# All engine queues, loads and PSUM banks of a four-layer graph network ordered anew

### What is the reference?

```python
h = jnp.maximum(_layernorm(x), 0.0)
x = x + gnn0(h, adj)      # e = leaky_relu(sj + si + ab); T = A*exp(e) / rowsum
                          # relu(h@Wk0+b0 + (T@h)@Wk1+b1 + (T@T@h)@Wk2+b2)
h = jnp.maximum(_layernorm(x), 0.0)
x = x + gnn1(h, adj)      # Wh = h@W; e = leaky_relu(Wh1 + Wh2.T), masked by adj > 0.5,
                          # softmax, @ Wh, elu
h = jnp.maximum(_layernorm(x), 0.0)
x = x + gnn2(h, adj)      # three layers adj @ (y @ W) + b, relu after the first two
h = jnp.maximum(_layernorm(x), 0.0)
x = x + gnn3(h, mask, adj, adj)
# 8 heads of 64: softmax(q @ k.T * scale) * 0.33 + 0.33 * adj + 0.33 * exp(-adj), @ v, @ W_out + b_out
```

### What was edited?

No computation is changed. The order of calls in the queues of all five engines is new, the numbers in `BANK` are new throughout, and with them most extra bank waits of TensorE's list are gone: 308 conditions stand on the removed lines of that list and 121 on the added ones. The one semaphore of the two attention loads is split in two. The idle matmuls become 12 and ten single ones, each with a bank of its own. The new lists were made so that large operations of VectorE and of GpSimd that have all operands in SBUF don't fall together.

```diff
-    WARM_UP = 13
+    WARM_UP = 12
...
-            "SUP2": ((1, 4), (1, 5), (0, 4), (6, 7), (1, 5), (5, 6), (1, 3), (3, 6)),
+            "SUP2": ((2, 3), (0, 1), (5, 2), (0, 4), (4, 2), (4, 7), (6, 7), (2, 5)),
...
-            "warm": (0,),
+            "warm": (0, 1, 2, 2, 2, 3, 3, 3, 3, 1, 4),
...
             load_weight("k2")
+            load_x(2)
             load_weight("k1")
-            load_x(2)
             load_bias_rows()
             load_weight("k0")
...
             high_part("k2", D)
+            f_h0(1)
             attention0_hi()
-            f_h0(1)
             high_part("k1", D)
+            high_part("k0", D)
             f_sup2(1)
-            high_part("k0", D)
             f_row_logit(1)
...
# VectorE
             f_hops(2)
-            low_part("wk", INNER)
+            f_x1(2)
             f_wh_logits(1)
-            f_x1(2)
             f_transition(3)
+            f_h0_lo(4)
             f_maxima1(1)
...
# TensorE
-            def keep_clock(count):
+            def keep_clock(i, count, /, **after):
+                free(after)
+                if i == 1:
+                    pe.wait_ge(sem["const_set"], 1)
                 for _ in range(count):
-                    mm(bank("warm", 1), warm[:, 0:P], warm[:, :])
+                    mm(bank("warm", i), warm[:, 0:P], warm[:, :])
...
-            pe.wait_ge(sem["const_set"], 1)
-            keep_clock(WARM_UP)
-            pe.wait_ge(sem["const_set"], 3)
-            keep_clock(3)
+            keep_clock(1, WARM_UP)
             attention_constant()
-            keep_clock(1)
+            keep_clock(2, 1)
+            f_transpose0(1)
+            keep_clock(3, 1)
+            keep_clock(4, 1)
+            keep_clock(5, 1)
             attention0()
-            keep_clock(1)
-            f_transpose0(1)
-            keep_clock(3)
-            f_hop2_hi(1, att0=1)
+            keep_clock(6, 1)
+            keep_clock(7, 1)
+            keep_clock(8, 1)
+            f_hop2_hi(1)
             f_hop2_lo(1)
             biases(c0=1)
-            keep_clock(1)
             f_logits0(1)
+            f_hop1(1)
             f_transpose0(2)
-            f_hop1(1, sup2=1)
-            attention1(bias_rows=1)
-            f_trans_T(1, trans=1)
-            f_hop0(1, bias_rows=1)
+            attention1()
+            f_trans_T(1)
+            f_hop0(1)
...
             f_wh_lo(1)
-            f_logits1(1, agg1=2)
-            f_hop1(3, trans=2)
-            f_trans_T(3, sup2=3)
-            f_hop0(3, trans=3)
+            f_transpose0(4)
+            keep_clock(10, 1, x1=2)
+            keep_clock(11, 1)
+            f_logits1(1)
+            f_hop1(3)
+            f_trans_T(3)
+            f_hop2_hi(4, h0_lo=4)
```

More of the change, by code:

```diff
@@ L737, in _ @@
-            s_sup_b(1)
-            f_trans_T(5)
+            f_h0(6)
+            f_elu(2)
+            f_trans_T(5)
+            f_wh(3)
+            s_sup_b(1)
+            f_logits1(3)
+            f_h1(4)
+            f_apply2(2)
+            f_agg1(5)
             f_exp1(3)
-            f_h0(6)
-            f_agg1(5)
-            high_part("wout", D)
+            f_sup2(6)
+            f_zt(2)
+            f_row_logit(6)
             f_neg(3)
+            f_elu(3)
+            s_h3(1)
             f_wh(4)
-            f_elu(3)
@@ L776, in _ @@
-            f_h0(7)
-            s_sup_b(2)
-            s_exps(0, 1)
+            s_exps(1, 1)
+            relu_hi(1, 4)
+            relu(1, 4)
             relu_hi(2, 3)
-            relu_hi(1, 4)
+            f_sup2(7)
+            f_wh(5)
+            s_h3(2)
+            s_sup_a(4)
             relu(2, 3)
[L782 to L788, removed]
+            f_logits1(5)
@@ L803, in _ @@
-            f_neg(5)
             s_exps(0, 2)
             s_exps(2, 2)
-            relu_hi(2, 4)
-            relu(2, 4)
+            s_exps(3, 2)
+            s_exps(1, 2)
+            f_trans_T(7)
+            f_wh(6)
+            f_agg1(7)
+            f_exp_adj(4)
+            f_neg(5)
+            f_logits1(6)
+            s_h3(3)
+            f_elu(5)
             s_v(2)
[L809 to L812, removed]
+            f_h0(8)
+            f_exp1(6)
@@ L832, in _ @@
+            f_elu(6)
+            s_ot(0, 2)
+            s_ot(1, 2)
+            s_exps(0, 3)
+            s_exps(3, 3)
+            s_exps(1, 3)
+            f_sup2(8)
+            f_row_logit(8)
+            f_apply2(6)
+            f_zt(5)
+            s_exps(2, 3)
+            relu_hi(1, 5)
+            f_h1(7)
             s_v(3)
@@ L1252, in _ @@
+            f_h0_lo(6)
             f_maxima1(3)
-            f_stats2(2)
-            f_att1(3)
-            f_h0_lo(6)
-            f_wh_logits(4)
+            norm_shift(2, 2)
             s_x3(1)
             s_stats3(1)
-            norm_shift(2, 2)
+            f_h1_lo(4)
+            f_att1(3)
+            f_stats0(7)
+            f_cap(4)
+            f_zt_lo(2)
+            s_apply3(1)
             f_pos(3)
-            s_apply3(1)
+            f_wh_logits(4)
             f_x2(3)
-            f_cap(4)
+            f_hops(5)
@@ L1291, in _ @@
             s_max(2, 1)
+            s_max(3, 1)
             s_max(1, 1)
-            s_max(3, 1)
+            f_hops(6)
+            f_x1(6)
+            f_h1_lo(5)
+            y_lo(1, 3)
             s_rsum(2, 1)
-            f_hops(6)
+            f_zt_lo(4)
+            s_x3(2)
+            s_stats3(2)
+            s_rsum(1, 1)
             f_h0_lo(7)
-            f_x1(6)
-            s_probs(2, 1)
-            f_stats1(6)
-            s_x3(2)
-            f_wh_logits(5)
-            s_rsum(0, 1)
@@ L1303, in _ @@
-            s_stats3(2)
-            y_lo(1, 4)
+            s_apply3(2)
+            y_lo(1, 4)
+            f_cap(5)
+            f_wh_logits(5)
+            s_rsum(3, 1)
+            s_rsum(0, 1)
+            s_probs(1, 1)
+            f_stats1(6)
             s_probs(0, 1)
-            s_at(2, 1)
-            s_apply3(2)
-            s_rsum(1, 1)
+            s_probs(3, 1)
             y_lo(2, 3)
+            s_h3_lo(2)
             f_apply1(6)
-            s_probs(1, 1)
-            s_rsum(3, 1)
@@ L1313, in _ @@
-            s_at(0, 1)
-            s_h3_lo(2)
-            f_cap(5)
-            s_probs(3, 1)
-            f_transition(7)
-            f_h1_lo(6)
-            f_apply0(8)
-            s_k_23(2)
             s_at(1, 1)
             f_maxima1(5)
+            s_probs(2, 1)
             s_at(3, 1)
+            s_at(0, 1)
+            f_stats0(8)
+            f_h1_lo(6)
+            s_at(2, 1)
+            s_k_23(2)
+            f_transition(7)
+            f_apply0(8)
+            s_ot_lo(1, 1)
@@ L1340, in _ @@
+            s_rsum(0, 2)
+            s_max(1, 2)
+            s_rsum(2, 2)
+            s_x3(3)
+            y_lo(2, 4)
+            s_stats3(3)
+            s_probs(0, 2)
+            s_rsum(1, 2)
             s_rsum(3, 2)
+            f_wh_logits(6)
             s_apply3(3)
             f_cap(6)
+            s_probs(1, 2)
+            f_maxima1(6)
+            s_at(0, 2)
             f_pos(5)
-            s_rsum(0, 2)
-            s_probs(0, 2)
+            s_at(1, 2)
+            s_probs(2, 2)
@@ L1364, in _ @@
-            f_pos(6)
-            f_x2(6)
-            f_stats2(6)
-            s_ot_lo(1, 2)
-            s_ot_lo(0, 2)
-            s_max(2, 3)
-            s_max(3, 3)
-            s_max(0, 3)
-            s_x4(0, 2)
+            s_at(3, 2)
+            f_pos(6)
+            s_k_23(3)
+            f_h0_lo(8)
+            f_x2(6)
+            s_ot_lo(0, 2)
+            s_max(0, 3)
+            s_max(3, 3)
+            s_ot_lo(1, 2)
+            s_max(1, 3)
+            f_stats2(6)
+            s_rsum(3, 3)
@@ L1373, in _ @@
+            norm_shift(2, 6)
+            s_rsum(1, 3)
+            s_x4(1, 2)
+            s_rsum(0, 3)
+            f_apply1(7)
+            s_x4(0, 2)
+            s_max(2, 3)
+            f_zt_lo(5)
+            s_probs(1, 3)
+            s_probs(0, 3)
+            s_x3(4)
+            s_probs(3, 3)
+            f_h1_lo(7)
+            s_stats3(4)
+            y_lo(1, 5)
+            s_apply3(4)
+            s_at(3, 3)
+            s_at(0, 3)
             s_rsum(2, 3)
-            norm_shift(2, 6)
@@ L1406, in _ @@
+            s_max(1, 4)
+            y_lo(2, 5)
+            s_max(3, 4)
+            s_ot_lo(1, 3)
+            s_rsum(1, 4)
+            s_ot_lo(0, 3)
+            s_rsum(3, 4)
+            s_max(2, 4)
+            y_lo(1, 6)
+            s_max(0, 4)
+            s_probs(1, 4)
             s_x4(0, 3)
-            s_max(2, 4)
             s_x4(1, 3)
-            s_max(0, 4)
-            s_rsum(1, 4)
-            s_probs(1, 4)
+            s_rsum(0, 4)
             s_x3(5)
-            s_rsum(2, 4)
@@ L1434, in _ @@
             f_pos(7)
             f_x2(7)
+            s_rsum(2, 4)
             f_stats2(7)
-            s_k_23(5)
+            f_hops(8)
+            s_h3_lo(5)
+            s_probs(2, 4)
+            s_at(0, 4)
```

(263 more changed lines are left out.)

841 lines of the change are left out of this document (332 added, 509 removed), and 40 rows, old and new, of the table BANK.

### What does the profiler show before the change?

One profiled execution on the slowest core, in us unless ns is written; L12 is line 12 of the kernel. 1 busy time (PEld: TensorE's weight loads), 2 busy tenths in 40 slices (PEclk: granted clock), 3 DMA queues, 4 the chain that ended last, 5 costly groups with the idle time before them and its releaser, 6 DMA issues.

```text
span 298.1 us, 7304 instructions; the slowest of 8 cores (296.3 to 298.1 us)
## 1 busy us (share of the span) xinstructions
PE 291.0 (98%) x2433; PEld 269.8 (91%) x2433; DVE 244.1 (82%) x905; ACT 193.0 (65%) x630; POOL 72.5 (24%) x98
## 2 busy tenths in 40 slices
PE   8999899999999999999999999999999999999995
PEld 3698799999999999989999999999999999989895
DVE  2699899999989998898998626898997868648994
ACT  1546865789757884794659662955865785428671
POOL 2101112324461043023413041613120334400001
PEclk9999999999999999999999999999999999999999
DMA  5955451200010000020000000100000001100002
GB/s 138 287 160 146 62 166 35 56 18 20 0 40 0 2 18 3 4 70 2 18 3 36 2 0 2 54 2 0 8 31 2 0 2 38 36 2 0 2 3 71
DMA packets 14895, 11.49 MB, mean 39 GB/s; under 512 B 2949, under 2 KB 13962, under 8 KB 14858
## 3 DMA queue, kind: packets, MB, share of 16 engines
q1 hardware_dynamic: 14858, 11.03, 13.2%
HBM read 8.93 MB, written 2.10 MB: 37 GB/s over the span
## 4 chain that ended last, share of the span: by engine, by line
PE 87%; DVE 5%; DMA 3%; ACT 1%; issue 1%; POOL 1%; SPq 1%; DVEq 0%; ACTq 0%
PE ps L1561 77%; PE ps L1864 5%; PE ps L1575 3%; DMA x<-x 3%; POOL rstd L365 1%; DVE stats L943 1%; DVE hn L956 1%; PE ps L1732 1%; PE ps L1693 1%; ACT area_a L664 1%; PE ps L1671 1%; DVE ot_lo L1165 0%; DVE h_lo L967 0%; SPq L266 0%; DVE edge L1015 0%
## 5 line engine op out<-in xcount | busy, mean ns | idle before, releaser
L365 POOL TENSOR_TENSOR rstd<-veps,expo 128x2 f32<-128x2 f32 x32 | 25.3, 791 | 107.7 <-DVE veps L951 107.6
L664 ACT ACTIVATE area_a<-ps,row_max 128x128 f32<-128x128 f32 x128 | 45.5, 404 | 8.4 <-DVE row_max L1143 8.4
L1143 DVE CUSTOM_DVE_ANT_0 ps<-penalty,ps 128x128 f32<-128x128 f32 x128 | 32.4, 325 | 2.0 <-PE ps L1561 2.0
L664 ACT ACTIVATION_READ_ACCUMULATOR area_a<-ps,row_max 128x1 f32 x128 | 31.1, 244 | 0.0
L943 DVE BATCH_NORM_STATS2 stats<-x 128x6 f32<-128x256 f32 x64 | 23.8, 413 | 4.5 <-DMA x<-x 4.3
L1561 PE MATMUL ps<-k_lo,h_hi 128*128 128x256 f32 (+1 forms) x96 | 27.0, 292 | 0.1
L404 POOL TENSOR_TENSOR x_biased<-x,bias_rows 128x512 f32<-128x512 f32 x8 | 10.6, 1323 | 63.7 <-DVE x L1174 48.4
L1561 PE MATMUL ps<-k_hi,h_hi 128*128 128x256 f32 (+1 forms) x96 | 26.1, 282 | 0.0
L1160 DVE TENSOR_TENSOR area_b<-ps,bias_T 128x512 f32<-128x512 f32 x32 | 21.3, 683 | 3.9 <-PE ps L1864 3.7
L1561 PE MATMUL ps<-k_hi,h_lo 128*128 128x256 f32 (+1 forms) x96 | 24.2, 294 | 0.0
L1153 DVE TENSOR_TENSOR area_a<-area_a,inv_exps 128x512 f32<-128x512 f32 x32 | 22.0, 690 | 0.3
(11 more groups left out here) (167 smaller groups left out, 929.5 us busy)
## 6 DMA issues: line engine op xcount, KB each, us to landing
x<-x SPq DMA_DIRECT2D x8, 256.0 KB, 3.6
out_x<-x SPq DMA_DIRECT2D x8, 256.0 KB, 2.2
area_a<-l_wqkv SPq DMA_DIRECT2D x3, 512.0 KB, 7.2
adj_ij<-adj SPq DMA_DIRECT2D x8, 128.0 KB, 5.5
adj_ji<-adj_t SPq DMA_DIRECT2D x8, 128.0 KB, 2.3
area_b<-l_wk SPq DMA_DIRECT2D x3, 256.0 KB, 7.3
area_c<-l_w SPq DMA_DIRECT2D x2, 256.0 KB, 8.5
area_c<-l_wout SPq DMA_DIRECT2D x1, 512.0 KB, 7.4
```

The lines of the kernel that those rows point to most:

```text
L365: gp.tensor_tensor(rstd[k][n % 2][:, :], veps[k][n % 2][:, :], expo[:, :], ALU.pow).then_inc(sem[f"rstd{k}"], 1)
L664: e = act.activation(half(exps, q)[:, i, :], bank(f"dots{q}", n)[:, i * N:(i + 1) * N], ACT.Exp, bias=half(row_max, q)[:, i:i + 1], scale= ...
L1143: last = dve.tensor_tensor_reduce(out=scores, in0=penalty[n % 2][:, q // 2, :], in1=scores, scale=1.0, scalar=CAP, op0=ALU.add, op1=ALU.mi ...
```

### What were the times without the change?

| | |
|---|---|
| median of 3 runs | 300.03 us (299.74 to 301.29) |
| profiled execution, slowest core | 299.88 us, its span 298.1 us |
| TensorE (PE) busy | 291.0 us, 98% of the span |
| TensorE weight loads (PEld) | 269.8 us, 91% |
| VectorE (DVE) | 244.1 us, 82% |
| ScalarE (ACT) | 193.0 us, 65% |
| GpSimd (POOL) | 72.5 us, 24% |
| chain that ended last | PE 87%, DVE 5%, DMA 3%, ACT 1%, POOL 1% |

### What was predicted before the run?

The prediction took TensorE to bound the kernel and summed 0.82 + 0.3 + 0.6 - 0.5 = 1.2 us less, for 298.8 us, with a range of 296.0 to 302.0 us.

### Did it help?

Change in run time: +0.48%.

The changed kernel took 301.68 us in the median of 20 runs (299.71 to 303.37), the kernel before 300.11 us in 20 runs beside them. The ratio is 1.0048, with a 95% interval of 1.0029 to 1.0066. It is slower by half a per cent, 1.4 us by the ratio and 1.6 us by the medians.

A forecast was written before the change was run, and what follows sets the result against it.

The forecast's parts named there:

- TensorE bounds the kernel, and an order of the queues can only win back its idle time ahead of 60 us: Whole kernel: TensorE idle 7.1 us in all, nearly unbroken busy from 60 to 285 us; only earlier idle and hidden stalls recoverable.
- The 0.82 us wait for wh_logits at 34.2 us goes: TensorE at 34.2 us: VectorE was late with wh_logits; the 1.2 us wk subtraction ahead is put off, saving 0.82 us.
- 0.3 us of shorter waits ahead of it go too: TensorE before 34.2 us: some 0.3 us of shorter waits expected to go.
- The split of k0 ahead of sup2 adds 0.5 us at the start: Start, on the way to the first logits: ScalarE's 0.63 us k0 split precedes the sup2 copy, little hidden, adding 0.5 us.
- Fewer wait conditions on TensorE take 0.6 us off: TensorE's list: 187 fewer wait conditions, estimated to take 0.6 us of hidden stalls off.
- Collisions of VectorE and GpSimd cost at most 0.2 us an instance: VectorE's 32 multiplies, 684 ns median and 893 at most: worst collision costs 0.2 us, so separating operations brings almost nothing.
- The way to a slower kernel: Dense middle: new banks tie TensorE to late readers, one short stall per each of eight pairs, some 4 us, for 304 us.

### Why was the prediction wrong?

The forecast was 1.2 us faster, 298.8 us, from idle time of TensorE that the new order would win back. The kernel became some 1.5 us slower, 301.68 against 300.11 us. By the later runs about half of that is lost at full clock, and the main cause of that half is the place of one load in SyncE's list; the other half goes with a lower clock of single cores, and its cause stays open.

The change put the load of adj of pair 3, which may not start before VectorE is done with the transition of pair 1 at 15.8 us, ahead of three weights of 512 KB each. SyncE's queue stood still for 6 us. The DMA engines worked off what had been issued before (their share was 0.56 between 14 and 15 us) and then stood nearly free (0.18 between 15 and 19 us); after that the weights ran at 19 to 29 us, together with x of pair 4. Behind the late loads ScalarE or VectorE stood still for 1 to 2.3 us, and TensorE, which bounds the kernel, waited up to 1.5 us for trans_T (the transposed transition matrix, which ScalarE copies) or 1.5 us for h_lo (the low part of a layer's input, which VectorE subtracts), on other cores in each execution.

With that one load moved back behind x of pair 4, the gap of 1.52 us on the core shown was gone and the changed kernel took 299.18 us instead of 300.55 us on the same chip, 299.67 us being the kernel before. Leaving out one run of each (305.04 and 324.90 us), the means are 299.46 us in 11 runs and 301.00 us in 10: 1.5 us less, with a 95% interval of 0.6 to 2.5 us. In runs with all cores at full clock the medians were 298.65 us with the load moved, 300.39 us without, and 299.62 us in the kernel before. So at full clock the change cost 0.8 us, and moving the load took off 1.7 us.

The load's place does this only together with the rest of the new order. In the kernel before, the same load moved ahead of the query and key weights gave 299.75 against 299.67 us, and the output weight's load and split moved forward gave 300.13 against 300.26 us; in neither did a core wait more than 0.3 us for trans_T or h_lo. Both moves together were not tried there. In the changed kernel, moving the output weight's split alone took away the wait for trans_T and left one of up to 1.7 us for h_lo, at 301.39 us.

The other half is the clock. A core whose TensorE had waited 1.9 us for trans_T ran the 3.4 us behind it at 1.2 GHz; its mean clock was 0.994, and half the clock for 3.4 us is 1.7 us lost, as an estimate. The time of a run is that of the slowest of eight cores, so one such core is enough. In the 20 runs of the result 56 of 160 core times of the changed kernel had a clock of 0.997 or less; in 17 later runs on two chips 8 of 136. The kernel before had 1 of 104, 10 of 200 and 4 of 216 on three chips. Not every gap of this length did it (2.3 us on another core of that execution did not), and a core also lost its clock behind a gap of 0.4 us. Moving the load back did not lower the number (5 of 88 core times against 5 of 80). What sets the chance stays open, as does why those 20 runs had so many.

The steps of the prediction, one by one:

- **TensorE bounds the kernel, and an order of the queues can only win back its idle time ahead of 60 us.** The first half is right. The second is the step that failed: the idle time was read on one core of one execution and could only shrink. The new order opened gaps that were not there, ahead of 60 us and, with 0.8 us at 70 us, behind it. It also made them differ between cores, which a median over the slowest of eight pays for: at full clock the median span of one core hardly changed (297.2 and 297.3 us), and the time rose by 0.8 us.
- **The 0.82 us wait for wh_logits at 34.2 us goes.** Right: that matmul starts without a wait at 33.08 us, and TensorE's idle time of 30 to 60 us fell from 1.08 to 0.45 us.
- **0.3 us of shorter waits ahead of it go too.** Wrong: on the profiled core the idle time rose from 0.59 to 1.16 us between 15 and 30 us, with 0.8 us of it in the wait for trans_T behind the late load, and from 1.86 to 2.29 us in the first 15 us, with a wait of 0.9 us for k_lo, whose cause was not tried. The whole list of loads was not costed. The question to ask was which entry of SyncE's list has to wait for an engine, and what stands behind it.
- **The split of k0 ahead of sup2 adds 0.5 us at the start.** Seen on single cores alone. On the profiled core k0 had landed and sup2 was copied at 11.49 us, sooner than the 11.91 us before. Where k0 landed late, TensorE waited 0.7 us for sup2, on one core of another execution of the changed kernel.
- **Fewer wait conditions on TensorE take 0.6 us off, and all in all the kernel gets 1.2 us faster.** A gain shows once the one load is moved back: the runs with all cores at full clock then take 298.65 us (6 runs), 0.97 us less than the 299.62 us of the kernel before (23 runs). With the runs in which a core lost its clock the ratio is 0.9992 (0.9969 to 1.0015), not clear of noise. No run shows the 0.6 us by itself, nor whether the gain comes from the conditions or from the rest of the new order. On the profiled cores TensorE counted as busy for 1.4 us less than before, 289.6 against 291.0 us, for nearly the same work, which fits fewer hidden stalls.
- **Collisions of VectorE and GpSimd cost at most 0.2 us an instance, and keeping them apart brings nothing.** Wrong in the size. Of VectorE's lines one had been read, with a maximum of 893 ns against 684. A neighbouring line had 776 against 284 before, and after the change, that was to keep such pairs apart, 1,225 against 286, with TensorE waiting 0.8 us. Moving GpSimd's addition one place took that gap away, with a time of 300.27 us against 300.51 us: less than the gap, and not clear of noise.
- **The way to a slower kernel** that was named, banks tied to late readers in the dense middle, did not come: from 90 us on, TensorE's busy time in each window is within 0.35 us of that before.

### What carries over to other kernels?

In an in-order DMA queue, look first for the entry that waits for an engine, and put every load that waits for nothing ahead of it; here that took 1.5 us off the changed kernel, while the same place of that load cost the kernel before next to nothing. Then check that no compute queue has a consumer of a late load ahead of work that the bounding engine needs. Where the time is that of the slowest of several cores, read the waits of all of them: a gap of 0 to 1.5 us, differing by core, can cost about its maximum. A gap ahead of a TensorE-bound stretch can cost more than its own length, since the clock may fall behind it, as it did for 3.4 us behind a wait of 1.9 us.

### What did the runs show of the hardware?

- The granted clock of TensorE fell on single cores, not on a whole die: from 1.00 to 0.50 for 3.4 us behind a 1.9 us wait. With the load of the output weight behind x of pair 4 and the value weight it stayed at 0.50 from 11 to 24 us on one core, behind a wait of 1.2 us for k_lo at 9 us, and that core's span was 303.2 us. With the output weight's split later on ScalarE it was at 0.50 from 14 to 17 us on one core, behind a gap of 0.4 us only. Other cores had gaps of 1.5 and 2.3 us and kept 1.00, so the length of the gap alone does not decide.
- A VectorE scaling of 128x128 that takes 0.28 us took 1.23 us when it began 0.12 us behind a GpSimd addition of 1.27 us. All of the delay fell on VectorE; GpSimd's addition took its usual time (1.27 to 1.30 us for the eight of that core).
- The same load order gave landing times that differ by over a microsecond between cores of one execution: ScalarE, which waited for the output weight, began its split at 24.05 us on core 0 and at 26.43 us on core 1, and TensorE's wait for trans_T behind it was 0 and 1.5 us.
